# Two hops of a graph network: the last two groups of quads become one, and ScalarE scales the messages of the last three groups

**Trace summary.** One profiled execution on the slowest core, in us unless ns is written; L12 is line 12 of the kernel. 1 busy time (PEld: TensorE's weight loads), 2 busy tenths in 40 slices (PEclk: granted clock), 3 DMA queues, 4 the chain that ended last, 5 costly groups with the idle time before them and its releaser, 6 DMA issues. The chain is left out here.

```text
span 1956.8 us, 40899 instructions
## 1 busy us (share of the span) xinstructions
PE 1450.5 (74%) x10162; PEld 1312.0 (67%) x10162; DVE 1683.6 (86%) x6214; ACT 1309.9 (67%) x6322; POOL 1131.1 (58%) x1203
## 2 busy tenths in 40 slices
PE   1356888888887747688887788765058988888887
PEld 1245788878886636587777777655047877777776
DVE  5266899999999726589999999999358999999998
ACT  0379889999993137689898899855145565555551
POOL 3477777777730067777776665000377777777730
PEclk7568999999998958899999999989578999999999
DMA  2112333333321221134554444324424555555644
GB/s 56 33 54 80 86 103 103 108 103 103 107 78 45 71 66 54 54 96 118 140 143 134 135 132 126 98 76 135 137 59 135 157 154 156 156 156 156 161 130 124
DMA packets 302435, 211.16 MB, mean 108 GB/s; under 512 B 29449, under 2 KB 283208, under 8 KB 302168
## 3 DMA queue, kind: packets, MB, share of 16 engines
q1 hardware_dynamic: 264248, 130.25, 23.6%
q0 software_dynamic: 37920, 77.74, 14.8%
HBM read 130.62 MB, written 77.25 MB: 106 GB/s over the span
## 5 line engine op out<-in xcount | busy, mean ns | idle before, releaser
L1906 POOL DMA_INDIRECT ec_raw<-x,src_col x391 | 369.3, 944 | 298.3 <-issue 295.9
L1382 POOL DMA_INDIRECT eb_raw<-sums,src_col x391 | 375.2, 960 | 282.5 <-issue 251.7
L1382 POOL DMA_INDIRECT ea_raw<-in_x,src_col x391 | 370.4, 947 | 140.0 <-issue 132.9
L1433 PE MATMUL eb_sum_ps<-eb_ring,eb_select 128*128 x1672 | 244.6, 301 | 80.9 <-issue 55.1
L1433 PEld LDWEIGHTS eb_sum_ps<-eb_ring,eb_select 128*128 128x128 f32 x1672 | 219.5, 207 | 103.0 <-issue 99.1
L1945 PE MATMUL ec_sum_ps<-ec_ring,ec_select 128*128 x1672 | 234.8, 292 | 64.0 <-DVE ec_stage L2093 46.8
L1945 PEld LDWEIGHTS ec_sum_ps<-ec_ring,ec_select 128*128 128x128 f32 x1672 | 210.1, 198 | 104.0 <-issue 98.0
L1433 PE MATMUL ea_sum_ps<-ea_ring,ea_select 128*128 x1672 | 227.9, 289 | 31.4 <-issue 19.7
L1433 PEld LDWEIGHTS ea_sum_ps<-ea_ring,ea_select 128*128 128x128 f32 x1672 | 208.5, 200 | 45.8 <-issue 42.9
L1977 ACT ACTIVATE ec_turned<-ec_turn_ps 128x512 f32<-128x512 f32 x98 | 58.6, 598 | 206.2 <-PE ec_turn_ps L1922 206.2
L1930 PE MATMUL ec_prod_ps<-w_l,ec_turned 128*128 128x256 f32 x784 | 190.8, 387 | 0.0
(11 more groups left out here) (284 smaller groups left out, 3894.9 us busy)
## 6 DMA issues: line engine op xcount, KB each, us to landing
sums<-ea_stage SPq DMA_DIRECT2D x98, 256.0 KB
x<-eb_stage SPq DMA_DIRECT2D x98, 256.0 KB
ec_stage<-x SPq DMA_DIRECT2D x196, 128.0 KB
eb_x_in<-in_x SPq DMA_DIRECT2D x97, 256.0 KB
out<-ec_stage SPq DMA_DIRECT2D x97, 256.0 KB
ea_raw<-in_x,src_col POOLq DMA_INDIRECT x391
eb_raw<-sums,src_col POOLq DMA_INDIRECT x391
ec_raw<-x,src_col POOLq DMA_INDIRECT x391
```

The lines of the kernel that those rows point to most:

```text
L1382: nc.gpsimd.indirect_dma_start(out=raw[:, at * D:(at + 1) * D], out_offset=None, in_=source, in_offset=bass.IndirectOffsetOnAxis(ap=c.src_ ...
L1433: return pe.matmul(sum_ps[n % 2][:, r * D:(r + 1) * D], select[n % 2][:, 3 * r + j, :], ring[:, bass.ds(where, D)], **flags)
L1906: nc.gpsimd.indirect_dma_start(out=raw[:, at * D:(at + 1) * D], out_offset=None, in_=x2, in_offset=bass.IndirectOffsetOnAxis(ap=c.src_col[ ...
```

**Old kernel.**

| | before |
|---|---|
| time, median of 3 runs | 1958.43 us (1957.13 to 1960.5) |
| the profiled execution's own time | 1958.62 us |
| its span | 1956.8 us |
| busy: TensorE matmul / weight load | 1450.5 us (74%) / 1312.0 us (67%) |
| busy: VectorE (DVE) | 1683.6 us (86%) |
| busy: ScalarE (ACT) | 1309.9 us (67%) |
| busy: GpSimd (POOL) | 1131.1 us (58%) |
| mean granted TensorE clock | 0.906 |

**Reference program.**

```python
def hyp_linear(x, W, b):                       # per row
    mv = proj(mobius_matvec(W, x))             # tanh(|Wx|/|x| * arctanh|x|) * Wx/|Wx|
    return proj(mobius_add(mv, proj(expmap0(b))))
def hyp_agg(x, src, dst, w):
    xt = logmap0(x)                            # arctanh(|x|) * x/|x|
    msg = w[:, None] * xt[src]
    return proj(expmap0(segment_sum(msg, dst)))
def hgcn_conv(x, src, dst, w, W, b):
    return hyp_act(hyp_agg(hyp_linear(x, W, b), src, dst, w))

h = relu(layernorm(x))
h = proj(expmap0(h))
h = hgcn_conv(h, src, dst, edge_weight, W1, b1)        # hop 1, "ea"
y = hgcn_conv(h, src, dst, edge_weight, W2, b2)        # hop 2, "eb"
x = x + y
h = relu(layernorm(x))
m = (edge_attr_2[:, :, None] * h[src][:, None, :]).reshape(-1, 256) @ W.T + b
return x + segment_sum(m, dst)                         # hop 3, "ec"
```

**Patch.** The group sizes of hops 1 and 2 become 3, 4 and thirteen times 7 (the last groups of 4 and 3 become one of 7). `LATE` is the first quad of the third group from the end, so quad 77: from there on ScalarE scales the messages, in four instructions of 128 by 128 per quad, with a semaphore of its own for the factors (`late_factors`) and one for the scaled quads (`late_scaled`), where VectorE scaled a quad in one instruction of 128 by 512.

```diff
-    plan = Plan([3, 4] + [7] * 12 + [4, 3])
+    plan = Plan([3, 4] + [7] * 13)
     PARTS = 3
     RAWS, TURNS, STAGES, XS = 8, 17, 4, 4
     nroots = 3 if normed else 2
+    LATE = plan.begin[-PARTS]
...
+    late_factors, late_scaled = sem("late_factors"), sem("late_scaled")
...
         def multiply_again(p):
             pe.wait_ge(taken, p + 1)
 
-            at_least(pe, scaled, p - 1)
+            at_least(pe, scaled, min(p - 1, LATE))
+            at_least(pe, late_scaled, p - 1 - LATE)
...
+        def scale_late(p):
+
+            par, k = place(p)
+            act.wait_ge(multiplied_again, p + 1)
+            act.wait_ge(late_factors, plan.group[p] - plan.group[LATE] + 1)
+            at_least(act, added, p - RING + AHEAD + 1)
+            for r in range(4):
+                last = act.activation(ring_quad(p)[:, r * D:(r + 1) * D], again_ps[p % 2][:, r * D:(r + 1) * D], ACT.Copy,
+                                      scale=facs[par][:, k + r:k + r + 1])
+            last.then_inc(late_scaled, 1)
...
                 take_turned(step - 1)
             if normed and step < NQ:
                 lift(step)
+            for p in plan.at(plan.back, step - 1):
+                if p >= LATE:
+                    scale_late(p)
             for n in plan.at(plan.evict, step):
...
             yield from link(v.tensor_tensor(facs[par][:, 0:n], cut(f), cut(al), ALU.mult))
+            if plan.begin[g] >= LATE:
+                dve.sem_inc(late_factors, 1)
...
         def add_bias(p, r):
             par, k = place(p)
-            dve.wait_ge(scaled, p + 1)
+            if p < LATE:
+                dve.wait_ge(scaled, p + 1)
+            else:
+                dve.wait_ge(late_scaled, p - LATE + 1)
...
             for p in back:
-                scale(p)
+                if p < LATE:
+                    scale(p)
                 meanwhile()
```

**Forecast.** The prediction took VectorE to set the pace at the ends of hops 1 and 2. From 1958 us it took 20 for the removed chains and 3 for the moved scaling: about 1936 us, between 1922 and 1951.

**Effect.** The edit saved 0.77% of the run time.

| | before | after |
|---|---|---|
| time, median | 1958.45 us (1957.13 to 1960.5, 4 runs) | 1943.79 us (1942.15 to 1943.98, 4 runs) |
| the profiled execution's span | 1956.8 us | 1942.2 us |
| busy: VectorE | 1683.6 us, 6214 instructions | 1639.7 us, 6032 instructions |
| busy: ScalarE | 1309.9 us, 6322 instructions | 1348.0 us, 6481 instructions |
| mean granted TensorE clock | 0.906 | 0.908 |

The ratio is 0.9923, with a 95% interval of 0.991 to 0.9935: 14.7 us less. VectorE lost 182 instructions: 42 scalings, two chains of 62 and 63 instructions, and 15 of a chain for target rows.

What follows compares the result with a forecast made beforehand.

Steps and rivals of the forecast that it cites:

- VectorE sets the pace at the ends of hops 1 and 2, so a removed chain comes off the time: Ends of hops 1 and 2: VectorE busy 9.3 to 10.0 of 10 us; a removed chain saves about 9 us per hop.
- The forecast put a link at 0.10 to 0.2 us: Chains of some 60 links per hop: 0.10 us of VectorE issue between other work, about 0.2 us with little between.
- Hop 2 saves 2 us more by a dropped short chain for its target rows: Hop 2's end: the merged group also drops a short chain for target rows, some 2 us.
- For the first six quads ScalarE is full, and the scaling costs 3 to 4 us per hop: First six quads scaled on ScalarE: it is full (9.97 of 10 us) and becomes the limit, losing 3 to 4 us per hop.
- For the quads behind them VectorE gains up to 9 us: 4 us in hop 1, 6 us in hop 2: The 15 quads behind the first six: up to 9 us gained, none in hop 1's last seven steps; 4 and 6 us counted.
- A step there, put at 3.1 us: Hop 1's last seven steps: about 3.1 us a step, from 68 matmuls in 10 us and 21 a step.
- the merged chains: Ends of hops 1 and 2: one chain fewer in each, worth 6 to 12 us, say 9 per hop.
- The scaling's term: Both hops' ends: 4 us gained in hop 1 and 6 in hop 2, less 7 of loss, gives 3 us gained.
- The way to end slower that the prediction named: Full ScalarE's longer scaling delays bias and summing at all 21 steps by over a microsecond: about 1965 us; slower 0.07.

**Why the prediction held in size, and where its sum was off.**

The prediction said 1936 us, between 1922 and 1951, and 14.7 us were gained where 22 were forecast (its terms add up to 23). The main cause of the outcome is the merged group: with the merge alone, VectorE still scaling everything, the kernel took 1941.5 us (ratio 0.9905, 0.9881 to 0.9928), and with ScalarE's scaling alone 1957.09 us (0.999, 0.9979 to 1.0002). The ends of the hops are measured here from VectorE's choosing of quad 74 (hop 1) or 75 (hop 2) to that of the last quad, 97.

- *VectorE sets the pace at the ends of hops 1 and 2, so a removed chain comes off the time.* Right. With the merge alone hop 1's end became 7.9 us shorter and hop 2's 9.4 us, where 9 us each were forecast. It is the stretch of the last chains, quads 80 to 88, that shrank in hop 1, from 48.4 to 40.5 us. The forecast put a link at 0.10 to 0.2 us; with 62 links removed in hop 1 it came to 0.13 us.
- *Hop 2 saves 2 us more by a dropped short chain for its target rows.* Hardly seen: with the merge alone hop 2, from the choosing of quad 75 to the start of VectorE's last finished row, became 8.5 us shorter, against hop 1's 7.9, so 0.6 us at most.
- *For the first six quads ScalarE is full, and the scaling costs 3 to 4 us per hop.* Right for hop 1, if a little low, where six steps (quads 74 to 80) went from 29.2 to 33.7 us with the scaling alone, as with the whole change, and back to 29.2 us when ScalarE began only at quad 84. In hop 2 the scaling alone cost nothing over those steps (36.5 to 36.1 us); on top of the merge it cost 3.5 us (34.9 to 38.4). The 9.97 of 10 us that stood for a full ScalarE was read at 1170 us in hop 2, some 60 us ahead of these quads. At these quads, in the kernel before, ScalarE (the fourth engine in a row) was nearly full in hop 1 and had room in hop 2:

```profile
575.00:585.00 10.00, 9.15 (x76) 8.52 (x75) 10.00 (x46) 9.62 (x49) 0.00 (x0) 1.00 0.19 55
...
1240.00:1250.00 10.00, 6.21 (x48) 5.43 (x46) 10.00 (x42) 8.36 (x56) 0.00 (x0) 1.00 0.38 107
```

- *For the quads behind them VectorE gains up to 9 us: 4 us in hop 1, 6 us in hop 2.* This is the step that failed, for hop 1. In hop 2 the scaling alone made the rest 5.1 us shorter. In hop 1 it made it 3.5 us longer, so the term was 7.5 us too good. I had the loop through ScalarE in view for the last seven steps, but took it to cost no more than the gain, and took the steps with chain links to be VectorE's own. In the eight steps from quad 88 to 96, without a chain, the scaling alone cost 2.2 us (26.7 to 28.9). A step there, put at 3.1 us, took some 3.6 us from quad 88 to 95 in the kernel before.

The sum came near because the term that carried it, the merged chains, was right: 17.3 us measured for 18 forecast. The scaling's term had the wrong sign: 3 us of gain were forecast, and the scaling alone lost 2.5 us (8.0 lost in hop 1, 5.5 gained in hop 2). It was luck that hop 2 gave back 3 us more than forecast and so made up for part of hop 1.

What happened in hop 1 shows in VectorE's timeline of the changed kernel. A bracket gives the idle time before an instruction and what ended it.

```profile
590.02 1.75 DVE L1739 TENSOR_TENSOR ea_select<-ea_held_ps,dst_in_tile 128x1536 f32<-128x1536 f32 x1
594.23 1.13 DVE L1755 SCALAR_TENSOR_TENSOR ea_ring<-ea_held_ps,ea_bias_facs,ea_ring 128x128 f32<-128x128 f32 x4 [2.46 <-ACT ea_ring L1511]
595.27 1.75 DVE L1739 TENSOR_TENSOR ea_select<-ea_held_ps,dst_in_tile 128x1536 f32<-128x1536 f32 x1
598.53 0.19 DVE L1682 TENSOR_TENSOR ea_log<-ea_logs 128x28 f32<-128x28 f32 x1 [1.51 <-ACT ea_logs L1555]
600.05 0.35 DVE L1755 SCALAR_TENSOR_TENSOR ea_ring<-ea_held_ps,ea_bias_facs,ea_ring 128x128 f32<-128x128 f32 x1 [1.33 <-ACT ea_ring L1511]
...
606.42 0.35 DVE L1755 SCALAR_TENSOR_TENSOR ea_ring<-ea_held_ps,ea_bias_facs,ea_ring 128x128 f32<-128x128 f32 x1 [2.86 <-ACT ea_ring L1511]
...
618.18 0.35 DVE L1755 SCALAR_TENSOR_TENSOR ea_ring<-ea_held_ps,ea_bias_facs,ea_ring 128x128 f32<-128x128 f32 x1 [2.96 <-ACT ea_ring L1511]
```

VectorE takes its instructions in order. It comes to the bias of a quad early, since it has no scaling to do, and stands still until ScalarE has scaled, 2.5 us at 594 us and still 2.9 and 3.0 us at 606 and 618 us, when ScalarE is no longer full. By then ScalarE itself waits for TensorE's repeated product (34.3 us over hop 1's 21 quads), and that comes behind the sums that wait for VectorE's choosing. So the scaling stands in a loop with the choosing, the sums, the repeated product and the bias, on either engine. On ScalarE, in four instructions, it takes 1.15 us there, on VectorE 0.69 us; with one wide instruction on ScalarE, 0.69 us, half of the cost from quad 88 to 96 was back (29.1 us in the change, 27.9 with the wide one, 26.7 with VectorE scaling). The other half is open; in the steps from quad 91 to 93 what was left lay between the choosing and the sums. The total of these waits:

```profile
DVE ea_ring L1755 <- ACT ea_ring L1511: 21.9, 16, 3.0
...
DVE ea_log L1682 <- ACT ea_logs L1555: 1.5, 1, 1.5
```

The bias waited 21.9 us; before, the scaling on VectorE waited 1.4 us for the product in the same stretch. In hop 2, where a step has four more VectorE instructions per quad for the target rows, the bias waited for ScalarE only 3.5 us from 1225 us on: VectorE mostly stayed the limit there, and what it handed over was gained.

The Trainium skill's page "Perfetto Trace Analysis", section "Optimizing Scalar/DVE Operations", says that where VectorE is saturated, moving work to ScalarE may make sense. This case's traces agree for hop 2 (5.5 us gained by it) and not for hop 1 (8.0 us lost), though VectorE was busy 9.4 of 10 us on average in hop 1 (600 to 670 us) and 9.8 in hop 2 (1220 to 1320 us).

The way to end slower that the prediction named, scaling on a full ScalarE holding up all 21 steps, happened in part: it cost hop 1 all but 1.2 us of what the merge had won there. What remains open is the net of the scaling in the whole time: with it the change took 1943.79 us in one session, without it 1941.5 us in another, which is within the intervals; the stretches of the trace put it at 3.2 us lost (6.7 lost in hop 1, 3.5 gained in hop 2).

**What to carry to other kernels.**

At the end of a pipeline, where one engine sets the pace, a chain of dependent small instructions comes off the time when it is removed: here 0.13 us for each of 62 links, a little more than its issue between other work (0.10 us) and less than half of the 0.28 us that a link takes where the next one waits for it with nothing between. Whether a chain is worth less in the middle of a hop was not tried. Before moving work from a busy engine to an idle one, follow the loop that the work stands in: a busy engine that runs in order wins nothing if the moved piece takes longer and the next thing it does is to wait for it. Compare the starts of one instruction per step, stretch by stretch; a sum over the whole time hid here that one hop gained 13 us and the other 1 us.

**What the runs showed of the hardware that was not expected.**

Where ScalarE runs without a break, the durations in its records grow while their starts stay as far apart. In the changed kernel's timeline of ScalarE (start, duration) the same pair takes this at 566 us and at 594 us:

```profile
566.28 0.28 ACT L1500 ACTIVATE ea_prod_sq<-ea_prod_ps 128x128 f32<-128x128 f32 x1
566.43 0.21 ACT L1500 ACTIVATION_READ_ACCUMULATOR ea_prod_sq<-ea_prod_ps 128x1 f32 x1
566.53 0.29 ACT L1500 ACTIVATE ea_prod_sq<-ea_prod_ps 128x128 f32<-128x128 f32 x1
...
594.64 0.53 ACT L1500 ACTIVATE ea_prod_sq<-ea_prod_ps 128x128 f32<-128x128 f32 x1
594.80 0.46 ACT L1500 ACTIVATION_READ_ACCUMULATOR ea_prod_sq<-ea_prod_ps 128x1 f32 x1
594.89 0.53 ACT L1500 ACTIVATE ea_prod_sq<-ea_prod_ps 128x128 f32<-128x128 f32 x1
```

An instruction of 0.28 us has become one of 0.53 us, but pair follows pair after 0.25 us both times. So ScalarE is not slower there, and a mean duration overstates the cost: the scaling's mean is 388 ns in the changed kernel, four in a row take 1.15 us when they stand alone, and in a full ScalarE the next instruction starts 1.00 us after the first of the four. The Trainium skill's page "Perfetto Trace Analysis", section "DVE / Act Engine Instruction", says that the reported end is the acknowledged write, and that the next instruction may begin ahead of it. The overlap in these rows agrees (starts 0.15 us apart at 0.28 us of duration); why the durations grow, no run here shows.

Kernels that do the same up to quad 72 of hop 1 reached it at times as different as 551.6 us (ScalarE from quad 84) and 558.1 us (one wide scaling), with 556.8 us in the kernel before. What sets this was not tried; it is why the stretches, and not only the times, were compared here.
